# Where the moments are shifted, where the attention products are formed, and in which steps the masks stand

### Which function is being tuned?

```python
# layer 0: 4 heads of 64, softmax over chunks of 256 keys
h = relu(layernorm(x))
q, k, v = h @ Wq.T + bq, h @ Wk.T + bk, h @ Wv.T + bv
scores = clip(q @ k_chunk.T / 8, -10, 10); scores = where(adj == 0, -10, scores)
ctx = sum over chunks of softmax(scores) @ v_chunk
out = layernorm(ctx @ Wo.T + bo + h) * gamma + beta
x = x + out
# layer 1: 4 heads of 64
h = relu(layernorm(x)); Wh = h @ W
ei, ej = Wh . a1, Wh . a2                 # per head
e = leaky_relu(ei + ej'); att = softmax(where(adj > 0, e, -9e15))
x = x + elu(att @ Wh)
```

### What does the change do?

VectorE keeps the statistics and their aggregation in the loop, but the two small operations behind them (variance plus epsilon, mean times -1) are done by ScalarE there; behind the loop VectorE still does them. The products of weights and attention vectors go to GpSimd, one step ahead of VectorE's sums. Six rows of the mask table are set anew, so that masks no longer stand in the steps of the residual and of the addition of `x`; their number, 28, stays.

```diff
-MASKS = ((2, 0, 1, 1, 1, 1, 1, 1), (1, 0, 1, 0, 1, 0, 1, 1),
-         (1, 0, 1, 0, 1, 0, 1, 1), (1, 0, 0, 1, 0, 0, 1, 0), (1, 0, 1, 0, 1, 0, 0, 1), (1, 0, 0, 1, 0, 0, 1, 0))
+MASKS = ((2, 0, 1, 1, 1, 1, 1, 1), (1, 0, 1, 0, 1, 1, 0, 1),
+         (1, 1, 0, 1, 1, 0, 1, 1), (1, 0, 0, 0, 0, 0, 1, 0), (0, 1, 1, 1, 0, 1, 0, 0), (1, 0, 0, 0, 1, 1, 0, 0))
+BY_SCALAR = (2 * (NI - 1), 2 * (NI - 1) - 1)
...
+    def moments_ready(i, done):
+        return (l_var_loop[i], 2 * done + 2) if done < BY_SCALAR[i] else (l_var[i], 2 * (done - BY_SCALAR[i]) + 2)
...
-            def statistics(i, n, hv):
+            def statistics(i, n, hv, finish=True):
...
-                dve.wait_ge(l_aggr[i], 2 * done + 2)
-                dve.tensor_scalar(mv[:, o:o + 2, 1], mv[:, o:o + 2, 1], EPS, None, ALU.add).then_inc(l_var[i], 1)
-                dve.tensor_scalar(mv[:, o:o + 2, 0], mv[:, o:o + 2, 0], -1.0, None, ALU.mult).then_inc(l_var[i], 1)
+                if finish:
+                    dve.wait_ge(l_aggr[i], 2 * done + 2)
+                    dve.tensor_scalar(mv[:, o:o + 2, 1], mv[:, o:o + 2, 1], EPS, None, ALU.add).then_inc(l_var[i], 1)
+                    dve.tensor_scalar(mv[:, o:o + 2, 0], mv[:, o:o + 2, 0], -1.0, None, ALU.mult).then_inc(l_var[i], 1)
...
-            def layer1_terms(j, kc):
-                dve.wait_ge(w1_in, 16 * (KC + 3))
-                dve.tensor_tensor(wa[:, kc * 2 + j, :].rearrange("p (h e) -> p h e", h=H),
-                                  waug[:, kc, 0:F].rearrange("p (h e) -> p h e", h=H),
-                                  att[:, :, j * DH:(j + 1) * DH], ALU.mult).then_inc(wa_made, 1)
-                dve.wait_ge(wa_made, (j * KC + kc) * 2 + 1)
+            def layer1_sum(j, kc):
+                dve.wait_ge(wa_product, j * KC + kc + 1)
                 dve.tensor_reduce(waug[:, kc, F + (1 - j) * H:F + (2 - j) * H],
...
-                        statistics(0, m, hv)
+                        statistics(0, m, hv, finish=False)
                     for m, hv in due("add_x", it, c):
                         add_x(m, hv)
-                        statistics(1, m, hv)
+                        statistics(1, m, hv, finish=False)
...
+            def shift_moments(i, n, hv):
+                done, o = 2 * n + hv, i * TI + hv * 2
+                act.wait_ge(l_aggr[i], 2 * done + 2)
+                nc.scalar.activation(mv[:, o:o + 2, 1], mv[:, o:o + 2, 1], ACT.Identity, bias=eps[:, 0:1]).then_inc(l_var_loop[i], 1)
+                nc.scalar.activation(mv[:, o:o + 2, 0], mv[:, o:o + 2, 0], ACT.Copy, scale=-1.0).then_inc(l_var_loop[i], 1)
...
                     for m in masks.get((it, c), ()):
                         lower_mask(m)
+                    for m, hv in due("residual", it, c):
+                        shift_moments(0, m, hv)
+                    for m, hv in due("add_x", it, c):
+                        shift_moments(1, m, hv)
...
+            def layer1_product(j, kc):
+                nc.gpsimd.tensor_tensor(wa[:, kc * 2 + j, :].rearrange("p (h e) -> p h e", h=H),
+                                        waug[:, kc, 0:F].rearrange("p (h e) -> p h e", h=H),
+                                        att[:, :, j * DH:(j + 1) * DH], ALU.mult).then_inc(wa_product, 1)
...
-                pool.wait_ge(l_var[i], 2 * done + 2)
+                pool.wait_ge(*moments_ready(i, done))
...
                     if old_it >= 0 and old_c:
                         add(old_it, old_c)
+                    if it == 1 and c + 1 in TERM_STEPS:
+                        layer1_product(*divmod(c + 1 - min(TERM_STEPS), KC))
```

More of the change, by code:

```diff
@@ L139, in stage_layer0 @@
     ln = [s.sb(f"ln{i}", [P, 2, TI]) for i in range(2)]
-    minus_half, minus_lim = s.sb("minus_half", [P, TI]), s.sb("minus_lim", [P, 1])
+    minus_half, minus_lim, eps = s.sb("minus_half", [P, TI]), s.sb("minus_lim", [P, 1]), s.sb("eps", [P, 1])
     ps_s = s.ps("ps_s", [P, TPC, 2, IB])
@@ L204, in stage_layer0 @@
     beta_less_one, h_by_vector = sems("bl", "hv")
-    wa_made, xin_in, hb_relu, hb_made, xb_made = sems("wa", "xin", "hbr", "hb", "xb")
+    wa_made, wa_product, xin_in, hb_relu, hb_made, xb_made = sems("wa", "wap", "xin", "hbr", "hb", "xb")
     y_proj, y_made, normed, gained, x1_made, x1_out = sems("yp", "y", "norm", "gain", "x1m", "x1o")
-    l_stat, l_aggr, l_var, l_rs, l_nb = (sems(f"{q}0", f"{q}1") for q in ("ls", "la", "lv", "lr", "lb"))
+    l_stat, l_aggr, l_var, l_var_loop, l_rs, l_nb = (sems(f"{q}0", f"{q}1") for q in ("ls", "la", "lv", "ll", "lr", "lb"))
     h2_made, turned, turn_saved, wh_proj, wh_saved, er_proj, er_saved = sems(
@@ L328, in load_xin @@
                 if n == 0:
-                    sp.wait_ge(wa_made, 4 * KC)
+                    sp.wait_ge(wa_made, 2 * KC)
                 elif n < NI - 1:
@@ L745, in centre @@
             def centre(n, hv):
-                dve.wait_ge(l_var[0], 2 * (2 * n + hv) + 2)
+                dve.wait_ge(*moments_ready(0, 2 * n + hv))
                 for t in (hv * 2, hv * 2 + 1):
@@ L783, in _ @@
             dve.memset(minus_lim[:, :], -LIM).then_inc(lim_set, 1)
+            dve.memset(eps[:, :], EPS).then_inc(lim_set, 1)
             dve.memset(held.ones[:, :], 1.0).then_inc(ones_set, 1)
@@ L836, in _ @@
                     if it == 1 and c in TERM_STEPS:
-                        layer1_terms(*divmod(c - min(TERM_STEPS), KC))
+                        layer1_sum(*divmod(c - min(TERM_STEPS), KC))
                     for m, hv in due("residual", it, c):
                         add_residual_h(m, hv, ps_p[:, :].rearrange("p (t f) -> p t f", t=2))
-                        statistics(0, m, hv)
+                        statistics(0, m, hv, finish=False)
                     for m, hv in due("add_x", it, c):
                         add_x(m, hv)
-                        statistics(1, m, hv)
+                        statistics(1, m, hv, finish=False)
                     for m in masks.get((it, c), ()):
@@ L942, in residual_h @@
                 act.wait_ge(xin_in, 16 * (n + 1))
-                act.wait_ge(wa_made, 4 * KC)
+                act.wait_ge(wa_made, 2 * KC)
                 if n < NI - 1:
@@ L991, in _ @@
             act.wait_ge(bias_made, 1)
-            act.wait_ge(lim_set, 1)
+            act.wait_ge(lim_set, 2)
             for b in range(NI):
@@ L1063, in _ @@
             act.wait_ge(apart, 1)
-            act.wait_ge(lim_set, 2)
+            act.wait_ge(lim_set, 3)
             nc.scalar.activation(held.tau[:, :, :], eterm[:, :, 0:H], ACT.Exp, scale=NEG).then_inc(terms, 1)
```

### What does the profiler show before the change?

How to read it: one execution, slowest core, us unless ns; L and a number is a source line. 1 busy time by engine, 2 the same in 40 slices (tenths; PEclk the granted TensorE clock), 3 DMA queues, 4 the chain that set the end, 5 groups by cost and what they waited for, 6 DMA issues and landing times. The chain is left out here.

```text
span 633.7 us, 10334 instructions; the slowest of 8 cores (627.3 to 633.7 us)
## 1 busy us (share of the span) xinstructions
PE 577.8 (91%) x3854; PEld 214.6 (34%) x3854; DVE 527.6 (83%) x684; ACT 319.1 (50%) x541; POOL 283.5 (45%) x184
## 2 busy tenths in 40 slices
PE   2999999889997979999898999888899999999975
PEld 2662223223333223333223333356333333323311
DVE  4549898988999797778797668775999999999994
ACT  2546877566764647763747655514993201201201
POOL 1304556757767867758677658841000200200201
PEclk9999999989999898999799999989999999999999
DMA  7531342123220104120003000321340001011011
GB/s 216 153 100 35 100 136 79 38 70 101 70 71 32 30 23 123 37 69 2 5 2 101 5 3 18 96 77 34 87 115 2 2 18 51 1 34 35 1 34 34
DMA packets 34682, 35.46 MB, mean 56 GB/s; under 512 B 8888, under 2 KB 25144, under 8 KB 34632
## 3 DMA queue, kind: packets, MB, share of 16 engines
q1 hardware_dynamic: 34632, 34.79, 19.5%
HBM read 29.82 MB, written 4.23 MB: 54 GB/s over the span
## 5 line engine op out<-in xcount | busy, mean ns | idle before, releaser
L1079 POOL TENSOR_TENSOR pair_sum<-ex 128x1024 f32<-128x1024 f32 x63 | 152.6, 2423 | 130.8 <-ACT ex L918 130.8
L685 DVE SCALAR_TENSOR_TENSOR ex<-ps_s,mask_log 128x1024 f32<-128x1024 f32 x128 | 154.6, 1216 | 42.2 <-PE ps_s L434 42.2
L918 ACT ACTIVATE ex<-ex 128x1024 f32<-128x1024 f32 x128 | 135.4, 1058 | 88.7 <-DVE ex L685 88.2
L434 PE MATMUL ps_s<-qT,kT 64*128 64x512 f32 x512 | 146.5, 643 | 21.2 <-DVE ex L685 20.9
L443 PE MATMUL ps_n<-ex,vt 128*32 128x512 f32 x1024 | 127.3, 616 | 0.0
L1285 PE MATMUL ps_n<-pr,hT 128*32 128x512 f32 x1024 | 122.4, 594 | 1.7 <-DVE pr L1364 1.0
L1364 DVE SCALAR_TENSOR_TENSOR pr<-rho,tau,m 128x1024 f32<-128x1024 f32 x96 | 120.8, 1325 | 0.0
L1547 POOL TENSOR_TENSOR fill<-whall,einv 128x512 f32<-128x512 f32 x8 | 13.7, 1728 | 168.7 <-DVE einv L1388 168.7
L434 PEld LDWEIGHTS ps_s<-qT,kT 64*128 64x128 f32 x512 | 51.2, 190 | 88.1 <-DVE ex L685 48.1
L1298 PE MATMUL ps_d<-pr,vrep 128*32 128x512 f32 x480 | 62.3, 593 | 4.5 <-DVE pr L1364 4.5
L1092 POOL TENSOR_TENSOR ctx<-ctx,num 128x512 f32<-128x512 f32 x44 | 60.3, 1370 | 0.3
(11 more groups left out here) (167 smaller groups left out, 548.4 us busy)
## 6 DMA issues: line engine op xcount, KB each, us to landing
adjt<-in_adjT SPq DMA_DIRECT2D x32, 512.0 KB, 3.9
ex<-in_x SPq DMA_DIRECT2D x4, 512.0 KB, 9.5
kT<-s_er SPq DMA_DIRECT2D x1, 2048.0 KB, 10.2
rho<-s_er SPq DMA_DIRECT2D x2, 1024.0 KB, 10.0
xo<-s_x SPq DMA_DIRECT2D x4, 512.0 KB, 8.9
out<-eb SPq DMA_DIRECT2D x8, 256.0 KB, 2.4
xin<-in_x SPq DMA_DIRECT2D x3, 512.0 KB, 4.6
s_x<-y SPq DMA_DIRECT2D x3, 512.0 KB, 3.2
```

What stands on the lines that cost most here:

```text
L434: mm = pe.matmul(ps_s[:, t, h, :], kT[half(h), it % 2, jt * P:(jt + 1) * P], qT[half(h), it % 2, :], start=True, stop=True)
L685: dve.scalar_tensor_tensor(out=ex[:, g % EXS, t, :, :], in0=ps_s[:, t, :, :], scalar=-LIM, in1=mask_log[:, it // KC % 2, c * TPC + t, :].u ...
L918: nc.scalar.activation(e, e, ACT.Exp).then_inc(probs, 1)
L1079: nc.gpsimd.tensor_tensor(pair_sum[:, g % PSS], ex[:, g % EXS, 0], ex[:, g % EXS, 1], ALU.add).then_inc(summed, 1)
```

### What were the times without the change?

| | before |
|---|---|
| median of 3 runs | 635.97 us (635.97 to 636.04) |
| profiled execution | 635.79 us, span of its slowest core 633.7 us |
| spans of the 8 cores | 627.3 to 633.7 us |
| mean granted TensorE clock of the cores | 0.975 to 0.990 |
| TensorE matmul busy | 577.8 us (91%) |
| VectorE busy | 527.6 us (83%) |
| ScalarE busy | 319.1 us (50%) |
| GpSimd busy | 283.5 us (45%) |

### What happened to the run time?

New time over old: 0.9678, so faster.

The changed kernel took 614.41 us (median of 4 runs, 614.20 to 618.28) against 635.97 us before: a ratio of 0.9678, 95% interval 0.9635 to 0.972, or 21.6 us less. The profiled execution is the longest of the four, 618.28 us; its slowest core is core 5 with 616.1 us, and the other cores took 606.3 to 612.2 us.

The account below looks back on a forecast made before the run. TensorE was taken to bound layer 0's loop, stopping for VectorE's clip. Some 12 us of waits and 4 us of clock made 16 us off 636, so 620 us, 8 times in 10 between 609 and 631.

Parts of the forecast that it names:

- The direction and the place: Layer 0 loop: TensorE bounds, its scores wait for VectorE's clip 20 times, 20.9 us; chance 0.85 of a faster kernel.
- A reading beside it: ScalarE and GpSimd, which take over the work, were both idle for a quarter or more of the stretches looked at.
- both stretches that the forecast looked at: One without residual work, TensorE busy 44.26 of 45 us at clock 1.00; the next, with residuals, 40.49 us at 0.92.
- The waits: Layer 0 loop: of the 20.9 us in which scores wait for the clip, some 12 us go.
- The clock: Three 45 us stretches at granted clock 0.92: worth up to 11 us, a third to a half back, 4 us.
- The masks: Moving them takes another 2 us or so off VectorE in some crowded steps; a bound is 1066 ns.
- iteration 2 holds six masks instead of five: Given, with the masks that remain, as a reason why the gain is less than the waits.
- The way to the other side: Stretching passes to VectorE's next mask or copy; with the other fears, new waits of 0.2 us a step, 640 us; slower 0.07.
- The second fear: ScalarE, working in order, holds its exponentials behind the statistics; part of the way to 640 us.
- The third: VectorE waits for the products that GpSimd now forms; part of the way to 640 us.

### Why was the prediction right, and where its sum was off?

**The main cause.** The change gave 21.6 us (635.97 to 614.41 us), because in the steps that hold a residual or an addition of `x`, the crowded ones, VectorE no longer falls so far behind, and TensorE waits less for the clip that empties its score bank. On core 4 these waits fell from 20.3 to 6.7 us, the granted TensorE clock over the loop of layer 0 rose from 0.97 to 1.00, and the loop went from 350.1 to 323.7 us. VectorE fell behind for two reasons, and both had to go: small tensor_scalar operations held until GpSimd's running operation ended (0.15 us of work, up to 2.37 us of time), and masks in the same steps, which add work and are held in the same way. With the small operations moved alone the kernel took 627.78 us (8.5 us less than the 636.28 of that comparison), with the masks moved alone 626.51 us (9.8 us less), and with both, the products left where they were, 614.67 us (21.6 us less). The sum of the parts is 18.3 us. That the two together give more than that shows best in the second residual's step of iteration 3 (iterations counted from 0): 9.0 us before, 8.8 with the small operations moved, 6.7 with the masks moved, 4.9 with both. In the three crowded steps that had held a mask TensorE waited 2.8, 3.4 and 2.2 us before, on every core; 2.6, 2.0 to 2.3 and 2.1 with the small operations moved alone; 0.5, 1.1 and, on seven of the eight cores, not over 0.4 us with the masks moved alone; and nowhere over 0.4 us with both.

**The direction and the place were right.** The forecast said that TensorE bounds the loop, that its stops are waits for VectorE's clip in the crowded steps, and that taking work off VectorE there shows in the time: 620 us, between 609 and 631. The measured 614.41 lies in the range. Both the waits and the clock gave more than their terms in the sum, 12 and 4 us, the clock by far. A reading beside it was off: GpSimd was not idle for a quarter of both stretches that the forecast looked at, but for 23% of the first (busy 34.56 of 45 us).

**The waits: 12 us forecast, 13.6 measured** on core 4, and as much in the median of the cores (20.4 to 6.8). The forecast took 24.3 us of work off VectorE; the loop of core 4 shows VectorE 25.8 us less busy (291.05 to 265.22).

**The clock: the term that was too small.** The forecast took a third to a half of the lost clock back, 4 us. On core 4 all of it came back: the matmuls of the loop were busy for 11.9 us less. In the kernel before, 2.76 us of idle in iteration 3 were followed by 16 matmuls in 3.64 us at a granted clock of 0.50 that take 1.92 at 1.00: nearly the ratio of the two levels, 1.2 and 2.4 GHz. The longest wait left on that core is 1.8 us, and its loop ran at 1.00. In the median of the cores the loop's clock went from 0.98 to 1.00, some 7 us of 346 by that rounding. The clock doesn't come back in proportion to the waits. With only the small operations moved the waits for the clip fell from 20.4 to 15.5 us (medians of the cores) and the clock stayed at 0.98; with only the masks moved they fell no further, to 16.1 us, and the clock rose to 0.99, on core 0 to 1.00 with 16.5 us of waits left. The lower clock behind the step of iteration 3 showed on five cores before, on seven with the small operations moved alone, and on none with the masks moved alone. So more of the clock came back with the masks than with the small operations; which feature of a wait decides it isn't shown.

**The masks counted for more than the forecast says.** It put a mask at some 2 us of VectorE in some of the crowded steps and gave their move no term of its own in the sum. Moved alone they were worth 9.8 us, as much as the small operations (8.5) within the scatter of the runs. That iteration 2 holds six masks instead of five was forecast as a cost; on five cores it took 39.1 to 39.2 us against 39.4 to 40.0 before, on the other three 41.6 to 41.7.

**The way to the other side was half there.** The forecast feared that what stretches the small operations passes to the next mask. It does: with the small operations moved alone, the masks took 64.9 us instead of 58.6, and the second residual's step of iteration 3 shrank only from 9.0 to 8.8 us. In the whole change the masks don't stand there, and the clip isn't held: its 128 instances took 1.20 to 1.23 us on every core, before and after. The additions of `x` took part of the hold over: the first four took 1.24, 0.67, 1.26 and 0.67 us on core 4 before, and 1.25, 1.38, 1.81 and 1.39 after. The second fear, that ScalarE holds its exponentials behind the statistics, shows as 4.4 us in which ScalarE waited for them on the slowest core; TensorE had no wait for ScalarE in the loop. The third, waits for GpSimd's products, came true as 3.6 us of VectorE's time on the slowest core, nearly the 3.8 us that the products had cost it: with the products back on VectorE the kernel took 614.67 us, which can't be told from 614.41.

**What stays open.** The profiled execution of the changed kernel took 618.28 us, the other three 614.2 to 614.6. Its slowest core spent 47.3 us in iteration 4 where the seven others spent 41.9; one mask there waited 3.1 us for its load. Why the load was late on that core wasn't tried. Iterations 1 and 2 fall into a shorter pattern on five cores (80.5 us together) and a longer one on three (84.8 to 84.9); the three are those on which the clock fell in iteration 1 (granted clock 0.50 from 121.47 to 128.29 us on core 5). What made it fall there isn't shown.

### What carries over to other kernels?

An operation on two elements that lasts 2 us isn't doing work; look at what the other engine is doing when it ends, and rewrite it in a form that isn't held (here a reduction, 157 ns) or give it to an engine with slack. Ask next what follows it in order: if that can be held too, the gain is passed on, and only both moves together pay. Where a wait of TensorE is followed by matmuls at half clock, count the slow matmuls into the price of the wait, and don't expect them back in proportion: here either part moved alone took much the same off the waits (20.4 to 15.5 or 16.1 us), and the clock of the loop went from 0.98 to 0.98 or to 0.99.

### What did the runs show of the hardware?

The same two-element work on VectorE took 1672 and 375 ns on the mean as tensor_scalar and 157 and 145 ns as a reduction, beside the same GpSimd work; on ScalarE it took 295 and 187 ns (medians). The hold isn't shared out: in the loop of the kernel before, each of the 72 small operations (of 160 on the eight cores) that took over 0.37 us ended 0.02 to 0.03 us after the end of a GpSimd operation. It falls on the next VectorE operation that can be held: with the small operations moved alone the masks went from 58.6 to 64.9 us, while the clip, which reads PSUM, took 1.20 to 1.23 us in every instance.
